# Order of the output projection in the round between attention and experts, four more weight casts in DRAM, and the order of the experts' rows

**Profiler page.** One profiled execution on the slowest core, in us unless ns is written; L12 is line 12 of the kernel. 1 busy time (PEld: TensorE's weight loads), 2 busy tenths in 40 slices (PEclk: granted clock), 3 DMA queues, 4 the chain that ended last, 5 costly groups with the idle time before them and its releaser, 6 DMA issues.

```text
span 1523.9 us, 22889 instructions; the slowest of 8 cores (1493.3 to 1523.9 us)
## 1 busy us (share of the span) xinstructions
PE 1269.8 (83%) x7240; PEld 656.6 (43%) x7240; DVE 623.2 (41%) x1185; ACT 661.0 (43%) x1034; POOL 263.6 (17%) x587
## 2 busy tenths in 40 slices
PE   4998899999989997777775398999698996988694
PEld 1333444444444443322332265564364644563451
DVE  6235777777777778504565103030110203030211
ACT  1222777777787777873333132240130503240310
POOL 3122333333233332110111000010000101010000
PEclk9999999999999999889797599999899998999897
DMA  9996999999999999999329799999999999999940
GB/s 150 124 111 93 118 119 114 111 115 109 115 111 115 111 108 141 182 149 188 107 81 144 169 220 225 251 222 245 199 247 231 219 213 208 256 232 253 206 109 18
DMA packets 31848, 245.34 MB, mean 161 GB/s; under 512 B 4824, under 2 KB 4952, under 8 KB 15712
## 3 DMA queue, kind: packets, MB, share of 16 engines
q0 software_dynamic: 21264, 163.66, 73.6%
q1 hardware_dynamic: 10448, 79.89, 17.1%
HBM read 369.35 MB, written 81.84 MB: 296 GB/s over the span
## 4 chain that ended last, share of the span: by engine, by line
PE 43%; issue 4%; another core or an unknown queue 2%; DVE 2%; ACT 1%; DMA 1%; DVEq 0%; POOL 0%; SPq 0%; ACTq 0%; POOLq 0%
PE ps_all L876 18%; PE ps_all L859 17%; PE ps_all L824 5%; PE ps_all L789 1%; PE ps_all L821 1%; DVE arena L1027 1%; DMA arena<-xs 1%; PE ps_all L869 1%; ACT arena L949 1%; DMA xs<-arena 1%; ACT arena L958 0%; DVE arena L982 0%; DVE arena L1080 0%; ACT arena L938 0%
## 5 line engine op out<-in xcount | busy, mean ns | idle before, releaser
L603 DVE TENSOR_REDUCE arena<-ps_all 128x1 f32<-128x512 f32 (+1 forms) x512 | 334.9, 672 | 152.8 <-PE ps_all L441 110.6
L958 ACT ACTIVATE arena<-ps_all,arena 128x320 bf16<-128x320 f32 x256 | 135.0, 527 | 439.3 <-PE ps_all L859 438.3
L582 ACT ACTIVATE arena<-ps_all 128x1024 bf16<-128x1024 f32 x320 | 278.0, 892 | 106.2 <-PE ps_all L466 103.9
L859 PE MATMUL ps_all<-arena 128*128 128x256 bf16 (+1 forms) x2048 | 271.6, 295 | 60.6 <-issue 34.1
L876 PE MATMUL ps_all<-arena 128*128 128x512 bf16 x1280 | 279.5, 381 | 6.8 <-DMA arena<-w 6.8
L859 PEld LDWEIGHTS ps_all<-arena 128*128 128x128 bf16 x2048 | 198.3, 101 | 135.0 <-issue 65.4
L441 PE MATMUL ps_all<-arena 128*128 128x512 bf16 (+3 forms) x640 | 210.8, 348 | 43.3 <-DVE arena L603 34.5
L876 PEld LDWEIGHTS ps_all<-arena 128*128 128x128 bf16 x1280 | 124.8, 98 | 160.9 <-issue 13.2
L466 PE MATMUL ps_all<-arena 128*128 128x512 bf16 (+3 forms) x640 | 173.1, 353 | 16.2 <-ACT arena L582 16.1
L413 PE MATMUL ps_all<-arena 128*128 128x512 bf16 x512 | 138.6, 385 | 32.4 <-DMA arena<-xt 15.1
L482 PE MATMUL ps_all<-arena 128*128 128x512 bf16 (+3 forms) x640 | 153.6, 357 | 0.2
(11 more groups left out here) (126 smaller groups left out, 996.7 us busy)
## 6 DMA issues: line engine op xcount, KB each, us to landing
arena<-w POOLq DMA_DIRECT2D x37, 2048.0 KB, 45.7
wcb<-w POOLq DMA_DIRECT2D x54, 1024.0 KB, 38.2
arena<-wcb SPq DMA_DIRECT2D x27, 2048.0 KB, 24.9
arena<-xs SPq DMA_DIRECT2D x8, 1028.0 KB, 20.5
arena<-x SPq DMA_DIRECT2D x16, 512.0 KB, 29.9
xs<-arena SPq DMA_DIRECT2D x8, 514.0 KB, 25.9
arena<-wqk POOLq DMA_DIRECT2D x8, 512.0 KB, 35.4
arena<-xt POOLq DMA_DIRECT2D x4, 1024.0 KB, 28.6
```

The lines of the kernel that those rows point to most:

```text
L582: a.activation(PT[s % NPT][:, 0:w], ps_st[s % 2][:, 0:w], AF.Exp, bias=0.0, scale=1.0).then_inc(s_ex, 1)
L603: v.reduce_max(MX[gg % 2][:, j, 1 - h, p:p + 1], ps_s[n % 2][:, 0:w], AX.X).then_inc(s_sr, 1)
L859: ii = t.matmul(work_f32(w)[:, 0:cols], ring8(n)[:, dc, (fc % 8) * 128:(fc % 8 + 1) * 128], XTe[:, dc, 0:cols], start=(dc == 0), stop=(dc ...
L958: a.activation(hT[:, fc, :], work_f32(w)[:, 0:CAP], AF.Relu, bias=b1s[:, e, fc:fc + 1], scale=1.0).then_inc(s_wev, 1)
```

**Timings so far.**

| | us |
|---|---|
| median of 3 runs | 1527.81 (1515.77 to 1539.12) |
| the profiled execution | 1525.41 |
| its span, slowest core (core 7) | 1523.9 |
| spans of the eight cores | 1493.3 to 1523.9 |
| TensorE busy | 1269.8 (83%) |
| VectorE busy | 623.2 (41%) |
| ScalarE busy | 661.0 (43%) |
| projection matmuls of the rounds (L824), first to last start | 692.3 to 820.1 |

**Task.**

```python
x = _layernorm(x + attn(x))        # softmax(q k^T / 8, causal) v, then Wo, + bo
logits = einsum('bsh,he->bse', x, w_router)
probs = softmax(logits); sel = argmax(probs); wgt = probs[sel]
for e in range(8):
    h = relu(xt @ w1[e] + b1[e])
    y = h @ w2[e] + b2[e]
    m = (sel_t == e) * wgt_t
    out = out + m[:, None] * y
x = _layernorm(x + out)
```

**Patch.** PRE takes in chunks 21 and 43 too, so that 29 chunks go through the bf16 copy. Their number makes four more casts in DRAM, and the last four of all are issued on GpSimd's queue behind the scatters of tiles 0 to 3. SyncE loads expert 0's rows, waits until they have arrived, and then loads those of experts 1 and 2. In a round TensorE projects first, then transposes the tile of two rounds ago, and does the logits of the tile of three rounds ago; ScalarE's copy and exponential, VectorE's routing and placing, and the prefix sum move one round later, and there is one round more. The transposition of expert 0's tokens moves into the branch on expert 0's count.

```diff
--- before.py
+++ after.py
@@ -19,7 +19,7 @@
 RING, NCH = 7, EX * 8
 NPT = 8
 
-PRE = [n for n in range(7, 64, 2) if n not in (21, 43)]
+PRE = list(range(7, 64, 2))
 NCV, CVW = len(PRE) * 2, 8
 
 
@@ -718,6 +718,8 @@
                 gp.indirect_dma_start(
                     xs_h[:, :], bass.IndirectOffsetOnAxis(ap=slot_i[:, k:k + 1], axis=0),
                     x1t[k][:, :], None).then_inc(s_sc[k], 16)
+                if k < 4:
+                    cast_weights(gp, NCV - 4 + k, 8)
                 if k == 9:
                     for b in range(2, 5):
                         gp.wait_ge(s_sc[b], 16)
@@ -758,8 +760,10 @@
                 s.dma_start(x1t[k][:, 0:1024], x_t[k]).then_inc(s_x[k], 16)
             for k in range(NTC):
                 s.wait_ge(s_sc[k], 16)
-            for e in range(3):
-                rows_in(e)
+            rows_in(0)
+            s.wait_ge(s_xr[0], 32)
+            rows_in(1)
+            rows_in(2)
             for n in range(RING, NCH):
                 e, j = divmod(n - RING, 8)
                 if j == 1 and 1 <= e < EX - 2:
@@ -800,7 +804,19 @@
                 ii.then_inc(s_pf, 1)
 
             t.wait_ge(s_wol, 16)
-            for i in range(NTC + 3):
+            for i in range(NTC + 4):
+                if i < NTC:
+                    if i >= 2:
+                        t.wait_ge(s_s1, i - 1)
+                    for half in range(2):
+                        sl = ps_o[i % 2][:, half * 512:(half + 1) * 512]
+                        t.matmul(sl, ones_row[:, :], bo_row[:, half * 512:(half + 1) * 512],
+                                 start=True, stop=False)
+                        for c in range(NHC):
+                            ii = t.matmul(sl, ZT[:, c, i * 128:(i + 1) * 128],
+                                          Wo_bf[:, c, half * 512:(half + 1) * 512],
+                                          start=False, stop=(c == NHC - 1))
+                    ii.then_inc(s_omm, 1)
                 k = i - 2
                 if 0 <= k < NTC:
                     t.wait_ge(s_xb, k + 1)
@@ -813,18 +829,7 @@
                         ii.then_inc(s_work, 1)
                     else:
                         transposed(k, xb1[:, k % 2, :])
-                if i < NTC:
-                    if i >= 2:
-                        t.wait_ge(s_s1, i - 1)
-                    for half in range(2):
-                        sl = ps_o[i % 2][:, half * 512:(half + 1) * 512]
-                        t.matmul(sl, ones_row[:, :], bo_row[:, half * 512:(half + 1) * 512],
-                                 start=True, stop=False)
-                        for c in range(NHC):
-                            ii = t.matmul(sl, ZT[:, c, i * 128:(i + 1) * 128],
-                                          Wo_bf[:, c, half * 512:(half + 1) * 512],
-                                          start=False, stop=(c == NHC - 1))
-                    ii.then_inc(s_omm, 1)
+                k = i - 3
                 if 0 <= k < NTC:
                     t.wait_ge(s_wev, k + 1)
                     if k > 0:
@@ -833,8 +838,8 @@
                         ii = t.matmul(ps_lg, XT1[:, k % 2, dc, :], wr_bf[:, dc, :],
                                       start=(dc == 0), stop=(dc == NDC - 1))
                     ii.then_inc(s_lg, 1)
-                if i >= 3:
-                    prefix(i - 3)
+                if i >= 4:
+                    prefix(i - 4)
             t.wait_ge(s_oh, 2 * NTC)
             t.wait_ge(s_pfr, NTC)
             t.matmul(ps_pf, ones_sq[:, :], CUM[:, NTC, :], start=True, stop=True).then_inc(s_cn, 1)
@@ -884,6 +889,8 @@
                     ii.then_inc(s_w2use, 1)
 
             def expert(e, tiles):
+                if e == 0:
+                    tokens(0)
                 up(e, 256 if tiles == 2 else CAP)
                 if e + 1 < EX:
                     tokens(e + 1)
@@ -905,7 +912,6 @@
                                 t.wait_ge(*w_arrived(n))
                             down(e, q, fc, tiles)
 
-            tokens(0)
             for e in range(EX):
                 with t.If(n_e[e] > 256):
                     expert(e, 3)
@@ -923,11 +929,11 @@
                 a.activation(rstd[:, :], lvar[:, :], AF.Exp, bias=0.0,
                              scale=-0.5).then_inc(s_rs, 1)
 
-            for i in range(NTC + 2):
+            for i in range(NTC + 3):
                 if i < NTC:
                     rstd_of(i)
-                if 1 <= i <= NTC:
-                    k = i - 1
+                if 2 <= i <= NTC + 1:
+                    k = i - 2
                     a.wait_ge(s_work, k + 1)
                     if k >= 2:
                         a.wait_ge(s_lg, k - 1)
@@ -937,10 +943,10 @@
                     a.wait_ge(s_nm, i + 1)
                     a.activation(x1t[i][:, 0:1024], x1t[i][:, 0:1024], AF.Identity,
                                  bias=nmb[:, 0:1], scale=rstd[:, 0:1]).then_inc(s_x1, 1)
-                if i >= 2:
-                    a.wait_ge(s_ls, i - 1)
-                    a.activation(lsub[:, i - 2, :], lsub[:, i - 2, :], AF.Exp, bias=0.0, scale=1.0,
-                                 accum_out=sumexp[:, i - 2:i - 1]).then_inc(s_ex1, 1)
+                if i >= 3:
+                    a.wait_ge(s_ls, i - 2)
+                    a.activation(lsub[:, i - 3, :], lsub[:, i - 3, :], AF.Exp, bias=0.0, scale=1.0,
+                                 accum_out=sumexp[:, i - 3:i - 2]).then_inc(s_ex1, 1)
 
             def tokens_out(e):
                 for q in range(3):
@@ -1029,10 +1035,10 @@
                 if i < NTC:
                     v.wait_ge(s_s1, i + 1)
                     norm_steps(xt, i)
-                if i >= 3:
-                    place(i - 3)
-                if 2 <= i < NTC + 2:
-                    route(i - 2)
+                if i >= 4:
+                    place(i - 4)
+                if 3 <= i < NTC + 3:
+                    route(i - 3)
                 if i < NTC:
                     v.wait_ge(s_rs, i + 1)
                     v.scalar_tensor_tensor(nmb[:, :], mv[:, 0:1], -1.0, rstd[:, 0:1], ALU.mult,
```

**Forecast.** It took the rounds as bound by a loop over engines and the experts by a nearly full DMA weight stream; 18 (rounds) - 3 (delay) + 3 (rows) + 4 (branch) + 10 (chunks) = 32, so 1495 us, range 1472 to 1522.

**After the run.** The kernel now needs 1.0% more time.

| | before | after |
|---|---|---|
| median of 3 runs, us | 1527.81 (1515.77 to 1539.12) | 1541.29 (1539.31 to 1541.72) |
| profiled execution, us | 1525.41 | 1539.31 |
| its span, us (slowest core) | 1523.9 (core 7) | 1537.9 (core 4) |
| first up matmul of expert 0, us from the start, median of 8 cores (range) | 853.0 (847.2 to 864.4) | 872.6 (869.7 to 875.4) |
| span behind that matmul, us, median of 8 cores | 653 | 646 |

The ratio is 1.0101, with an interval of 1.0058 to 1.0144: the change made the kernel slower by about 1%. The up matmul is the first of an expert's two matmuls, so its start for expert 0 marks the end of the rounds and of what stands between them and the experts. The lower two rows, worked out from the starts of the up matmul and the spans of all cores, say where the time went: expert 0 begins 20 us later, and what follows is 7 us shorter.

A forecast was written before the change was run, and what follows sets the result against it.

The forecast's parts named there:

- The price: Casts and chunks on the converting queue: priced from its 73.6% of 16 engines for 163.66 MB; four casts about 30 us.
- The room: Middle of the rounds: the idle DMA share, with DMA 0.41 busy from 720 to 760 us, holds most of the casts.
- the strongest way to the other side: Rounds: casts delay scatters, tiles 13 to 15 load late, rounds stall by 25 us, experts return nothing: 1532 us.
- The rounds: Token-tile rounds, 692 to 835 us: projecting first takes a round from about 8 to 6.9 us, saving 18 us.
- The round of delay: End of the rounds: the extra round gives back 3 us, where the chain is serial anyhow.
- The rows of expert 0 first, and the tokens in the branch: Between last scatter and first up matmul: expert 0's rows alone save 3 us, the branch ahead of its tokens 4.
- The gap of 5.17 us: Between the first tokens' copies and the first up matmul: the branch ahead of the tokens hides most, 4 us.
- The two chunks among the experts: Among the experts: two more chunks from the bf16 copy give 14 us less DMA work, 10 us counted as gain.
- The price of 14 us: Among the experts: 2.1 MB estimated at 14 us on the converting queue against 7 on the plain one.

**Why the prediction was wrong.**

It forecast 1495 us, a gain of 32 us; the kernel takes 1541.29 us against 1527.81, a ratio of 1.0101. ("First up matmul" below is the start of expert 0's first matmul, and "behind it" what is left of the span, both as medians of the eight cores.)

**The cause of the outcome.** The four casts in DRAM, put among the scatters of the rounds, delay the first expert's matmuls by 41 us (the first up matmul is at 872.6 us with them and at 831.3 without), while what follows is only 12 us shorter with the two chunks that they buy (646 against 658 us). The net cost is 28 us: with casts and chunks taken out of the change the kernel takes 1513.4 us, 0.9912 of before, and with them alone, put into the kernel before, 1532.6 us, 1.0039.

**The step that failed.** The prediction priced the casts at 30 us of DMA time, held the idle share of the rounds to be room for most of it, and put them at nothing in the sum. They cost 41 us at the first up matmul. Two things were wrong.

- The price. It took the converting queue's average over the whole kernel, 73.6% of the span for 163.66 MB, which is 6.9 us for each MB. That average mixes casts with weight loads. In the attention stage nearly everything on that queue is such a cast. Core 4 before, 300 to 500 us, the queue and its issues:

```profile
q0 software_dynamic: 3289, 22.43, 99.9%
...
wcb<-w POOLq DMA_DIRECT2D x20, 1024.0 KB, 37.3
arena<-wqk POOLq DMA_DIRECT2D x2, 512.0 KB, 34.0
```

  Twenty casts of 1 MB and two loads of half of that filled 200 us: an estimate of 9.5 us for a cast and 38 for four.

- The room. The idle DMA time was read from the slow rounds (0.42 busy over 80 us on core 4, 46 us idle). Even there it did not hold the casts: with the casts alone, in the old rounds, the first up matmul came 14 us later (867.3 against 853.0), as VectorE waited 18.7 to 30.2 us on every core for the residual tile whose load waits for a scatter behind the casts. And the same change makes the rounds shorter; with that, and without the casts, the share in the same window is 0.84, 13 us idle. The bytes moved in it rose by a third only (108 to 145 GB/s), so the shorter rounds alone don't account for the doubled share; the rest stays open. Two parts of one change were each given the same idle time. The parts alone give 0.9924 (rounds) and 1.0039 (casts), a product of 0.996; together they gave 1.0101, so 1.4%, about 21 us, comes only when they stand together. The rest of the change brought the first up matmul 22 us forward without the casts (853.0 to 831.3) and not at all with them (867.3 with the casts in the old kernel, 872.6 in the changed one): the casts then set when the rounds end.

**The stall on the queue was named, as the strongest way to the other side, and it came; it isn't the root.** The scatter of tile 5 stood behind the casts and took 61.0 us to land, tile 15's residual load waited for it and took 23.39 us more, and the rounds stalled. The stall was not the 25 us that were named: on core 4 VectorE waited 38.2 us for tile 15 and 54.0 us for residual tiles in all. The Trainium skill, "DMA: Bandwidth & Descriptors", section "Two DMAs through the same engine are not ordered", says that within one queue of a DMA engine descriptors start in order; the trace agrees, as scatters landed after 35.5 us in the median with the casts among them and after 8.5 us in the kernel before. But moving the casts behind the scatters of tiles 6 to 9 removed most of the stall (3.1 us were left on core 4, 14.2 on core 3) and left the time at 1.0071: the last scatter then took 50 us. And put behind the last scatter they slowed even the rows of expert 0, which come on another queue, to 33.85 us from 7.59, and the time was 1.0071 again. The same page of the Trainium skill, section "Issuing engines are not separate DMA queues", says that transfers issued from different engines run on the same 16 DMA engines and interleave; that run agrees: the rows were slowed by casts issued from another engine, with the DMA engines at 1.09 busy. What is shown is that the cost follows the number of casts (first up matmul at 831.3, 849.1 and 872.6 us with 0, 2 and 4), and that three places in the stage gave 865 to 873 us. Which share of the 34 us that stay in every place is waiting in the queue and which is sharing of the engines was not separated.

**The rounds: right mechanism, under-sized.** Projecting first was to take a round from 8 us to 6.9, 18 us saved. Without the casts VectorE's additions of the residual to tiles 0 and 15 start 87 to 88 us apart on all cores, 5.8 us a round. Before it was 110.4 us on core 4 (7.4 a round) and 122.8 on core 7 (8.2), which the prediction had read. So 23 to 36 us were saved. On core 4 the last scatter was issued 22 us earlier. At the first up matmul 22 us were left in the median, and 14 in the time. On cores 3 and 4, which end last in most runs, the first up matmul came 18 us earlier, and the span behind it grew by 5 to 7 us. The round of delay, put at 3 us against, can't be seen by itself in these runs.

**The rows of expert 0 first, and the tokens in the branch: 7 us forecast, none measured.** With the rounds' new order alone the kernel took 0.9924 (0.9890 to 0.9958), with those two as well 0.9912 (0.9892 to 0.9933); the intervals would hide a few us. The gap of 5.17 us ahead of the first up matmul was read on core 7, the slowest of the one profiled execution of before. It is real there and on four more cores, and the branch ahead of the tokens closes it. These five are the cores with at most 256 rows for expert 0, which run the Else side of the branch (matmuls of 256 columns). Cores 1, 3 and 4 run the If side (320 columns) and never had it, and core 3 or 4 ended last in every profiled execution of the other kernels. Expert 0's rows took 7.59 us when loaded first and 7.96 in the kernel before (core 4): they were ahead of the others anyhow.

**The two chunks among the experts: 10 us forecast, 7 to 12 measured, by the mechanism forecast.** Behind the first up matmul 646 us are left, against 653 in the kernel before and 658 in the change without casts and chunks. The kernels that differ in this also differ in when expert 0 starts, and three kernels with 27 chunks spread by 5 us, so the size is no sharper than that. TensorE's waits for chunks on the converting queue show the mechanism: 25.2 to 27.2 us in the three kernels with 27 chunks and 9.6 to 16.6 in the four with 29 (medians of eight cores). The price of 14 us came from the queue averages; a stretch among the experts, core 4 before, 1100 to 1300 us, gives less:

```profile
q0 software_dynamic: 2351, 23.91, 67.4%
q1 hardware_dynamic: 2120, 21.60, 32.5%
```

That is 5.6 us for each MB on the converting queue and 3.0 on the plain one: an estimate of 11 us less DMA work for two chunks of 2.1 MB that change queues.

**What to carry to other kernels.**

Idle transfer time is one account for the whole change: if one part shortens the stage whose idle time another part fills, the room has to be worked out from the shortened stage. Price a transfer by a stretch where the queue carries little else, not by the queue's average over kinds: the average of 6.9 us for each MB was too low for the casts (9) and too high for the loads among the experts (5.6). And ask of every transfer put into a stage which later transfers are waited for: here moving the casts only changed who waited, while taking them out gave the 14 us that the new order of the rounds was worth. Last, before a gap on one core is priced, look which side of a branch that core runs, and whether the cores that end last run the same.

**What the runs showed of the hardware that was not expected.**

Converting copies from DRAM to DRAM kept the DMA engines full at low rates (of bytes written): 99 GB/s at a share of 1.09 from 800 to 830 us with the four casts in flight behind the last scatter, and 113 GB/s in attention, where they are nearly all of the traffic, against 231 GB/s at 1.01 in the kernel before from 960 to 1040 us, where plain and converting loads into on-chip memory run side by side. A plain load on the other queue was slowed more than fourfold beside them: expert 0's 1.3 MB took 33.85 us instead of 7.59 on core 4, and 29.4 to 34.0 instead of 5.6 to 8.4 on the eight cores.

A gap of 5.0 to 6.1 us ahead of the first matmul behind a branch came on the five cores that run the Else side and on none of the three that run the If side, in the kernel before and in the one with the rounds' new order alone. With the transposition of expert 0's tokens, and its wait for data, put inside the branch it was gone on all eight.
